# Residual chain and normalising moved from VectorE to ScalarE, GpSimd and TensorE, softplus limit moved from GpSimd to VectorE

## What was changed

The residual is added by TensorE (a product with the identity at the start of the output projection's sum) in place of VectorE; ScalarE takes the sum out of PSUM. The scaling by the norm goes to ScalarE (three pieces), the weighting by `normf` and the accumulation to GpSimd (one instruction each, 128 x 768). The normalising of tokens goes to ScalarE, with a scale and a shift that GpSimd forms, and the copy of tokens to ScalarE in one instruction. The shift of the tokens reads PSUM. The limit of the softplus chain goes from GpSimd to VectorE. The three taps of the convolution, formed in a row behind the scan before, are spread: one ahead of the drive, one between drive and scan, one behind the scan. The semaphore that told all uses of `misc` apart by one count is replaced by waits on each use's reader.

```diff
-T_GATE, T_SILU, T_RES, T_SQ, T_POW, T_ACC, T_MOVE = 2, 8, [10, 13], 14, 15, 16, 17
+T_GATE, T_SILU, T_EVAC, T_POW, T_SCALE, T_WEIGHT, T_ACC, T_MOVE = 2, 8, [10, 13], 14, 15, 16, 17, 18
...
-T_TAKE, T_TOKV, T_TOKQ, T_NORM = [21, 23], 23, 24, 25
+T_TAKE, T_SHIFT, T_TOKV, T_TOKQ, T_NORM = [21, 23], [22, 24], 24, 25, 26
...
+                out = misc[0:n, (j % 2) * D:(j % 2) * D + D]
+                if j == 0 and d == 0:
+                    pe.wait_ge(moved, batch(u, 2, 2))
+                nc.tensor.matmul(out, ident[0:n, 0:n], r_cur[0:n, j, :], start=True, stop=False)
                 for m in range(EC):
-                    mm = nc.tensor.matmul(misc[0:n, (j % 2) * D:(j % 2) * D + D], y2[:, m, t0:t0 + n],
-                                          w_out[d][:, m, :], start=(m == 0), stop=(m == EC - 1))
+                    mm = nc.tensor.matmul(out, y2[:, m, t0:t0 + n], w_out[d][:, m, :], start=False, stop=(m == EC - 1))
...
+            def take_out(u, g):
+
+                got(u, f"out{g}")
+                if g == 0:
+
+                    if later(due := cnt(u, 2, -2)):
+                        act.wait_ge(acc_p, due)
+                    nc.scalar.activation(s_tok[:, 0:2, :].rearrange("p a n -> p (a n)"), misc[:, :], ACT.Copy).then_inc(s_done, 1)
+                else:
+                    n = TT[2][1]
+                    nc.scalar.activation(s_tok[0:n, 2, :], misc[0:n, 0:D], ACT.Copy).then_inc(s_done, 1)
+
+            def scale_out(u):
+
+                act.wait_ge(q_done, cnt(u, 1, 1))
+                for j, (t0, n) in enumerate(TT):
+                    a = nc.scalar.activation(s_tok[0:n, j, :], s_tok[0:n, j, :], ACT.Copy, scale=rms[0:n, j:j + 1])
+                a.then_inc(scaled, 1)
+
+            def move_tokens(u):
+
+                q = batch(u, 1)
+                act.wait_ge(moved, q * 2 + 1)
+                if u[1]:
+                    got(u, "out1")
+                    act.wait_ge(acc_p, cnt(u, 2, -2))
+                nc.scalar.activation(hr_cur[:, :, :, :].rearrange("p a j n -> p (a j n)"),
+                                     hr_new[:, :, :, :].rearrange("p a j n -> p (a j n)"), ACT.Copy).then_inc(moved, 1)
+
+            def normalise(u, q):
+
+                act.wait_ge(tok_q, q * 2 + 2)
+                for a, (x, of) in enumerate(((r_new, moved), (u_tok, u_done))):
+                    for j, (t0, n) in enumerate(TT):
+                        r = nc.scalar.activation(x[0:n, j, :], h_new[0:n, j, :], ACT.Identity, scale=scales[0:n, a, j:j + 1],
+                                                 bias=shifts[0:n, a, j:j + 1])
+                    r.then_inc(of, 1)
 
...
+                    for g in range(2):
+                        if before and step == T_EVAC[g]:
+                            take_out(u, g)
+                    if before and step == T_EVAC[1]:
                         squares(u)
+                    if before and step == T_SCALE:
+                        scale_out(u)
+                    if own and u[1] % 2 == 0 and step == T_MOVE:
+                        move_tokens(u)
...
+            def shift_tokens(u, q, j):
+
+                dve.wait_ge(tok_v, q * 13 + (1 + 2 * j))
                 if j == 0:
-                    got(u, "tok0")
 
                     if later(due := q * 2):
                         dve.wait_ge(moved, due)
-                    nc.vector.scalar_tensor_tensor(h_new[:, 0:2, :], rows2(misc[:, :]), 0.0, tok_scale.rearrange("p (a n) -> p a n", a=1).to_broadcast([128, 2, D]),
-                                                   ALU.max, ALU.mult).then_inc(free, 1)
-                else:
-                    got(u, "tok1")
-                    n = TT[2][1]
-                    nc.vector.scalar_tensor_tensor(h_new[0:n, 2, :], misc[0:n, 0:D], 0.0, tok_scale[0:n, :],
-                                                   ALU.max, ALU.mult).then_inc(free, 1)
+                h = h_new[:, 0:2, :] if j == 0 else h_new[0:TT[2][1], 2, :]
+                nc.vector.tensor_tensor(h, token_rows(j), to_rows(tok_shift, j), ALU.add).then_inc(tok_v, 1)
 
...
-            def normalise(u, q):
-
-                dve.wait_ge(tok_q, q + 1)
-                for j, (t0, n) in enumerate(TT):
-                    nc.vector.tensor_scalar(u_tok[0:n, j, :], h_new[0:n, j, :], mv[0:n, j, 0:1], scales[0:n, 1, j:j + 1],
-                                            ALU.subtract, ALU.mult).then_inc(u_done, 1)
-                for j, (t0, n) in enumerate(TT):
-                    a = nc.vector.tensor_scalar(r_new[0:n, j, :], h_new[0:n, j, :], mv[0:n, j, 0:1], scales[0:n, 0, j:j + 1],
-                                                ALU.subtract, ALU.mult)
-                a.then_inc(moved, 1)
-
-            def move_tokens(u):
-
-                q = batch(u, 1)
-                dve.wait_ge(moved, q * 2 + 1)
-                nc.vector.tensor_copy(h_cur[:, 0:2, :], h_new[:, 0:2, :])
-                nc.vector.tensor_copy(r_cur[:, 0:2, :], r_new[:, 0:2, :])
-                n = TT[2][1]
-                nc.vector.tensor_copy(h_cur[0:n, 2, :], h_new[0:n, 2, :])
-                nc.vector.tensor_copy(r_cur[0:n, 2, :], r_new[0:n, 2, :]).then_inc(moved, 1)
-
-            def convolve(u, m):
+                nc.vector.tensor_scalar(minus_mean[:, :], mv[:, :, 0], -1.0, None, ALU.mult).then_inc(tok_v, 1)
+
+            def convolve(u, m, k):
 
                 p, d = after(u), (u[1] + 1) % 2
-                dve.wait_ge(xa_done, cnt(p, EC, m + 1))
-                for k in range(TAPS - 1):
-                    if k:
-                        dve.wait_ge(conv, cnt(p, 3 * EC, 3 * m + k))
-                    s = TAPS - 1 - k
-                    out, of = ((s, L), (0, L - s)) if d == 0 else ((0, L - s), (s, L))
-                    x = xc[d][:, m, out[0]:out[1]]
-                    a = nc.vector.scalar_tensor_tensor(x, misc[:, of[0]:of[1]], vec[d][:, m, k:k + 1], x, ALU.mult, ALU.add)
-                    a.then_inc(conv, 1)
-                dve.wait_ge(conv, cnt(p, 3 * EC, 3 * m + 3))
-                dve.sem_inc(free, 1)
+                if k == 0:
+                    dve.wait_ge(xa_done, cnt(p, EC, m + 1))
+                else:
+                    dve.wait_ge(conv, cnt(p, 3 * EC, 3 * m + k))
+                s = TAPS - 1 - k
+                out, of = ((s, L), (0, L - s)) if d == 0 else ((0, L - s), (s, L))
+                x = xc[d][:, m, out[0]:out[1]]
+                nc.vector.scalar_tensor_tensor(x, misc[:, of[0]:of[1]], vec[d][:, m, k:k + 1], x, ALU.mult, ALU.add).then_inc(conv, 1)
+
+            def limit(u):
+
+                dve.wait_ge(sp_a, cnt(after(u), 4, 2))
+                nc.vector.tensor_scalar(spm[:, :, :], spm[:, :, :], LOG_T, None, ALU.min).then_inc(sp_min, 1)
 
...
-            def residual(u, g):
-
-                got(u, f"out{g}")
-                n = TT[2][1]
-                if g == 0:
-                    nc.vector.tensor_tensor(s_tok[:, 0:2, :], rows2(misc[:, :]), r_cur[:, 0:2, :], ALU.add).then_inc(s_done, 1)
-                else:
-                    nc.vector.tensor_tensor(s_tok[0:n, 2, :], misc[0:n, 0:D], r_cur[0:n, 2, :], ALU.add).then_inc(s_done, 1)
-                dve.wait_ge(s_done, cnt(u, 2, g - 1))
-                dve.sem_inc(free, 1)
-
-            def accumulate(u):
-
-                d = (u[1] + 1) % 2
-                dve.wait_ge(q_done, cnt(u, 1, 1))
-                for j, (t0, n) in enumerate(TT):
-                    nc.vector.scalar_tensor_tensor(s_tok[0:n, j, :], s_tok[0:n, j, :], rms[0:n, j:j + 1], tok_rows[0:n, 4, :],
-                                                   ALU.mult, ALU.mult).then_inc(acc_v, 1)
-                if d == 0:
-
-                    dve.wait_ge(h2_sent, batch(u, 48, 1))
-                other = h_cur if d == 0 else acc
-                n = TT[2][1]
-
-                dve.wait_ge(acc_v, cnt(u, 5, 1 - 5 + 3))
-                nc.vector.tensor_tensor(acc[:, 0:2, :], s_tok[:, 0:2, :], other[:, 0:2, :], ALU.add).then_inc(acc_v, 1)
-                nc.vector.tensor_tensor(acc[0:n, 2, :], s_tok[0:n, 2, :], other[0:n, 2, :], ALU.add).then_inc(acc_v, 1)
-
...
+            def taps(u, step, k):
+                for m in range(EC):
+                    if step == F_X[m] + 1:
+                        convolve(u, m, k)
+
             def unit(u, before=True, own=True, nxt=True):
-                for step in range(SS if own else T_ACC + 1):
+                for step in range(SS if own else T_GATE + 1):
                     if before and step == T_GATE:
                         gate(after(u, -1), 1)
                     if own and step == T_GATE + NS:
                         gate(u, 0)
+                    if nxt:
+                        taps(u, step, 0)
                     at_u, s = at(u, step + 1)
                     if s % 2 == 0 and (own if at_u == u else nxt):
                         drive(at_u, s)
+                    if nxt:
+                        taps(u, step, 1)
                     if own:
```

(218 more changed lines are left out.)

4 lines of the change are left out of this document (removed).

## The computation

```python
h = gamma * (relu(windows(x) @ W + b) - mean) * rsqrt(var + eps) + beta
r = layernorm(h)                              # the residual of the block
for direction in (forward, backward):
    u = rmsnorm(r, norm_w)
    x, z = split(u @ in_proj)                 # 512 channels each
    x = silu(conv4(x) + conv_b)               # 4 taps along time
    dt_low, Bm, Cm = split(x @ x_proj)        # 64, 16, 16
    dt = softplus(dt_low @ dt_proj + dt_b)
    s = exp(dt * A) * s + (dt * x) * Bm       # scan over time, 16 states
    y = (sum(s * Cm) + x * Dp) * silu(z)
    out += rmsnorm(y @ out_proj + r, normf)
h2 = h + out
return h2 + experts(layernorm(h2))
```

## Where the time went without the edit

| | before |
|---|---|
| time, median of 3 | 4212.93 us (4210.79 to 4213.82) |
| profiled execution | 4213.67 us, span 4211.9 us |
| VectorE (DVE) busy | 3551.4 us, 84% |
| GpSimd (POOL) busy | 3294.3 us, 78% |
| TensorE (PE) busy | 2985.6 us, 71% |
| ScalarE (ACT) busy | 2247.6 us, 53% |
| mean granted TensorE clock | 0.873 |

### One profiled run, no edit

One profiled execution on the slowest core, in us unless ns is written; L12 is line 12 of the kernel. 1 busy time (PEld: TensorE's weight loads), 2 busy tenths in 40 slices (PEclk: granted clock), 3 DMA queues, 4 the chain that ended last, 5 costly groups with the idle time before them and its releaser, 6 DMA issues. The chain is left out here.

```text
span 4211.9 us, 51816 instructions
## 1 busy us (share of the span) xinstructions
PE 2985.6 (71%) x10140; PEld 1784.6 (42%) x10140; DVE 3551.4 (84%) x4564; ACT 2247.6 (53%) x4393; POOL 3294.3 (78%) x2008
## 2 busy tenths in 40 slices
PE   2677777677777777777777777777777773445987
PEld 1344444344444444444444444444444441334775
DVE  2699899989899999999999899999999995886566
ACT  0556565556555555555555555555565651113765
POOL 4588888888888888888888888888888984663376
PEclk8798999998989898989898889898989987556999
DMA  1233434333333333334343333333333334524898
GB/s 56 95 139 117 143 116 143 116 136 123 136 123 136 123 136 121 138 118 141 116 143 116 135 124 135 124 136 120 139 118 136 122 128 142 201 93 151 256 333 292
DMA packets 234141, 591.66 MB, mean 140 GB/s; under 512 B 21569, under 2 KB 147282, under 8 KB 233682
## 3 DMA queue, kind: packets, MB, share of 16 engines
q1 hardware_dynamic: 215890, 540.58, 36.4%
q0 software_dynamic: 18048, 49.31, 3.6%
HBM read 518.45 MB, written 104.77 MB: 148 GB/s over the span
## 5 line engine op out<-in xcount | busy, mean ns | idle before, releaser
L947 POOL TENSOR_TENSOR pr<-hs,grp 128x742 f32<-128x742 f32 x1024 | 1823.7, 1792 | 493.5 <-DVE hs L800 481.6
L430 PE MATMUL y_ps<-pr,ident 128*128 128x371 f32 x4096 | 1617.6, 527 | 676.0 <-POOL pr L947 358.2
L800 DVE TENSOR_TENSOR_SCAN hs<-da,dbx 128x744 f32<-128x744 f32 x1024 | 1721.2, 1697 | 143.5 <-ACT da L592 51.9
L592 ACT ACTIVATE da<-dt,neg_a 128x370 f32<-128x370 f32 x2048 | 1083.0, 561 | 881.4 <-DVE hs L800 877.4
L430 PEld LDWEIGHTS y_ps<-pr,ident 128*128 128x128 f32 x4096 | 815.8, 209 | 1368.9 <-POOL pr L947 571.8
L937 POOL TENSOR_TENSOR dbx<-dtx,grp 128x742 f32<-128x742 f32 x512 | 890.2, 1739 | 6.9 <-DVE dtx L772 6.9
L401 PE MATMUL misc<-u_t,w_in 128*128 128x371 f32 x1024 | 456.6, 576 | 166.6 <-ACT sz L525 121.5
L783 DVE TENSOR_TENSOR dbx<-dtx,b_ps 128x742 f32<-128x742 f32 x512 | 464.4, 907 | 15.0 <-DVE s_tok L814 9.2
L602 ACT ACTIVATE b_ps<-grp 128x371 f32<-128x371 f32 x512 | 242.4, 473 | 292.4 <-DVE dbx L783 246.5
L401 PEld LDWEIGHTS misc<-u_t,w_in 128*128 128x128 f32 x1024 | 221.6, 226 | 368.6 <-ACT sz L525 150.9
L1647 POOL DMA_INDIRECT h_all<-y_dram,taken x188 | 186.3, 991 | 173.9 <-SPq L1263 107.1
(11 more groups left out here) (147 smaller groups left out, 3345.1 us busy)
## 6 DMA issues: line engine op xcount, KB each, us to landing
grp<-rows_dram SPq DMA_DIRECT2D x512, 742.0 KB, 3.9
x_dram<-in_zeros SPq DMA_DIRECT2D x15, 2176.0 KB, 12.1
h_all<-x_dram SPq DMA_DIRECT2D x84, 384.0 KB
y_dram<-h_all SPq DMA_DIRECT2D x84, 384.0 KB
w_all<-in_experts SPq DMA_DIRECT2D x8, 2048.0 KB, 20.7
h_all<-h_dram SPq DMA_DIRECT2D x46, 128.0 KB
out<-h_all SPq DMA_DIRECT2D x46, 128.0 KB
h_all<-h_dram SPq DMA_DIRECT2D x3, 1536.0 KB, 6.8
```

The costliest lines, as they stand in the source:

```text
L430: mm = nc.tensor.matmul(y_ps[:, m, 0:L], ident[:, :], pr[s % NP][:, m, 0:L], start=(n == 0), stop=(n == NS - 1))
L592: a = nc.scalar.activation(da[s % NA][:, m * LP + 1:m * LP + L], dt_[d][:, MC * p + m, 1 - d:L - d], ACT.Exp, scale=neg_a[d][:, MC * p + m ...
L800: nc.vector.tensor_tensor_scan(o, a, b, 0.0, ALU.mult, ALU.add).then_inc(h_done, 1)
L947: nc.gpsimd.tensor_tensor(pr[s % NP][:, :, 0:L], hs[s % NH][:, :, d:d + L], grp[g % NG][:, s % 2, None, :].to_broadcast([128, MC, L]), ALU ...
```

## A guess before measuring

VectorE was taken to bound the scan units, GpSimd close behind. About 16 us gained a pair less 13 for tap stalls left 3, about 50 us over 16 pairs: 4160 us, range 4040 to 4285.

## Timing with the edit

Run time went up by 2.6%.

The changed kernel takes 4321.29 us (median of 4 runs, 4320.69 to 4322.16), the kernel before 4212.65 us: 2.6% slower, ratio 1.0258 (95% interval 1.0241 to 1.0276). The profiled execution has a span of 4319.7 us.

What follows compares the result with a forecast made beforehand.

Steps and rivals of the forecast that it cites:

- VectorE sets the pace: Through the 32 scan units VectorE limits the time, GpSimd close behind: busy 21.15 and 19.60 of 24 us in the convolution.
- the work taken off it: Output weightings, additions, token normalising and moving leave VectorE: 4 to 6 us gained without tokens, 10 to 12 with, about 16 a pair.
- VectorE takes the limit for 2 us: Softplus limit moved to VectorE: an estimated 2 us there, while GpSimd loses 4.58 us and gains two products of about 3.7 us.
- The first tap will wait for ScalarE's decay: Convolution chunks: ScalarE makes the early tap's input only behind the decay, which waits for the scan; VectorE stands about 1.8 us.
- Four such stalls: About 1.8 us at each of a unit's four convolution chunks, less drain: 6 to 7 us a unit, 13 a pair.
- 0.3 us of drain: Between the convolution's taps: some 0.3 us saved by spreading them, set against the stalls.
- Net: Over 16 pairs of units: 3 us gained a pair, about 50 us in all, giving 4160 us.
- The strongest other way: ScalarE, waiting in order for output products, GpSimd's power and token scales, delays decays 2 to 3 us a unit: 4240 us; slower 0.37.

## Review

### Why the prediction was wrong

Forecast were 4160 us, in a range of 4040 to 4285; measured were 4321 us. The main cause of the slowdown is that the first tap of each convolution chunk was put ahead of the drive and the scan of its step, where its input is not ready yet: at all 128 chunks VectorE now stands still there, 334.0 us in all, where it was 49.3 us before. With the three taps put back in a row behind the scan, and all else as changed, the kernel took 4003.8 us in place of 4321.3; with the taps spread in the kernel before and nothing else changed it took 4517 us in place of 4214. The early tap costs 303 to 317 us, and the rest of the change gains 210. (A unit is one sequence in one direction; a pair is two, of which one also forms the next tokens.)

- *VectorE sets the pace, and the work taken off it shortens a pair of units by 16 us.* Right in its direction, a little high in size. With the residual chain, the tokens and the limit moved and the taps left alone, the time fell by 210 us (4213.9 to 4003.8). In the steady units that was 8.3 us in one that forms tokens (forecast 10 to 12) and 5.4 in one that does not (forecast 4 to 6): 13.7 us a pair, where 16 were forecast. A part was given back: the scan intervals of step 14, where ScalarE takes the output's sum from PSUM and squares it, grew by 1.4 to 1.6 us; in step 18 VectorE's gate now waits for TensorE's sums, 53.4 us in the whole kernel where it was 6.1; and the limit cost VectorE 3.02 us in the mean and not 2.

- *VectorE takes the limit for 2 us, and GpSimd is rid of 4.58.* Close to neutral for the time: with the limit left on GpSimd, beside the moved residual chain and the taps behind the scan, the kernel took 4019.4 us against 4003.8. No row was named for the 2 us: the limit took 0.92 us in 16 of its 32 uses and 5.33 in 15.

- *The first tap will wait for ScalarE's decay.* The mechanism was right, and so was its size where nothing else was in the way: at the third and the fourth of the four channel chunks VectorE stood 1.71 us, forecast 1.8. ScalarE works in order: at the third, TensorE's product was complete at 1586.63, and ScalarE still formed the decay from 1586.71 and the tap's input only from 1587.71. With the input formed ahead of the decay the kernel took 4248.4 us, so the decay's place in that order is worth 73 us of the 317. The Trainium skill ("TensorE: Matmul & The Clock Gate", the table at its head) lists the queues of ScalarE and VectorE as strictly first in, first out; the traces agree: with the input ahead of the decay that stall falls from 1.71 to 0.69 us.

- *Four such stalls, less 0.3 us of drain each (VectorE's wait for its own last tap), cost 6 to 7 us a unit, 13 a pair.* This is the step that failed: against the taps put back it is 10.05 to 10.41 us a unit, 20.5 a pair. One chunk stood for all four, and that was the third, the cheapest kind; four times its loss of 1.56 us would have been 6.3. The second loses 3.2 to 3.8 us: its product on TensorE stands behind sums that wait for VectorE's gate, so ScalarE is idle for 1.91 us too, and VectorE stood 3.70 us in one unit, 4.16 in the mean of 28. A part of this is TensorE's clock: behind 4.07 us of idle time the granted clock was 0.57 there, and the product took 2.52 us; over the 28 units it took 2.46 us in the mean, with the taps put back 1.56, and the way from the gate to ScalarE's pass 5.08 us and 3.56. From these averages the way is about 1.5 us longer, an estimate of what the lower clock adds at most; no run separates it. The kernel before showed a wait, where VectorE was idle for 0.97 us at just this chunk although drive and scan still covered it. The first loses about 2 us. Another 1.3 us come up in step 9, behind the convolution: ScalarE's block of two table loads and two silu passes begins behind the decay that waits for the scan of step 7, and two of the last chunk's taps used to fill VectorE's time beside it; now they are done earlier, and VectorE waits 3.04 us for the next decay where it waits 1.77 with the taps together. And the drain was no credit of the spreading: 29.2 us of it remained with the taps spread alone, 28.5 before.

- *Net.* A gain of 16 less a cost of 13 a pair gave 3 us gained; the runs give 13.7 less 20.5, which is 6.8 lost, and times 16 pairs is the measured 108 us. The gain was 2.3 us too high and the cost 7.5 too low.

- *The strongest other way was 4240 us, by ScalarE's new waits for outputs and scales beside the stalls.* The time ended on that side and further, but these waits were not the main cause. In the kernel with the residual chain moved and the taps behind the scan VectorE's waits for decays are 55.4 us in all, hardly more than the 51.9 before. What ScalarE does hold up are its copies of B, which stand behind the output's sum, its squares and its scaling in its order: VectorE waits 49.6 us in all for them (5.9 before), 1.5 us a unit. That kernel, with all of these waits, gains 5%. That the first tap's place and not the spreading itself is at fault is shown by the kernel with all three taps in a row ahead of the drive, 4356 us.

### What to carry to other kernels

Before an instruction is moved earlier on the engine that sets the pace, write down when its input is ready on every link of the chain (here product, decay ahead in the order, input), and do so for each place where the instruction stands, not for one of them: a wait that already shows a little idle time although other work covers it has no cover left to lose. A change with two parts is to be summed part by part: here 210 us gained and more than 300 lost hid in a difference of 108. Work removed from one engine's stretch can also be work that covered another engine's block, as the last taps did beside the silu.

### What the runs showed of the hardware

Some of VectorE's instructions last as long as GpSimd's beside them. The limit over 1484 columns takes 0.92 us in the 16 uses in which GpSimd is idle, and 5.33 us in 15 uses that span three instructions of GpSimd. An instruction over 3 columns (`norm_x`) took 0.17 us in all 17 uses of the kernel before, where GpSimd was idle or in the last 0.1 us of a product; after the change it has a median of 1.77 us. VectorE's timeline, and GpSimd's:

```profile
1544.31 1.77 DVE L800 TENSOR_SCALAR norm_x<-mv 128x3 f32<-128x3 f32 x1
1546.00 0.15 DVE L801 TENSOR_SCALAR norm_x<-mv 128x3 f32<-128x3 f32 x1
...
1544.30 1.76 POOL L983 TENSOR_TENSOR dbx<-dtx,grp 128x742 f32<-128x742 f32 x1
```

It begins and ends with GpSimd's drive, in 16 of its 17 uses, and its twin behind it takes 0.15 us. The Trainium skill ("SBUF — State Buffer", "Who interferes with whom") says that the two engines share a pair of SBUF ports, that `tensor_scalar` can take it in its two-port modes, and that whichever instruction comes first holds it to its end while the other stands blocked. The trace agrees, with 1.77 us beside 1.76. So a small instruction that comes to stand at the start of a GpSimd product, in place of its end, can cost ten times what its row showed before.
